# A fused transformer block: the second half's first three tiles are normalised and key-convolved inside the attention loop

**Profile.** The page is one execution under the profiler, slowest core; times in us unless marked ns, Lnnn a source line. Parts: engine busy times, 40 slices in busy tenths (PEclk is TensorE's granted clock), DMA queues, the critical chain, the costliest instruction groups (busy, mean ns, idle before and its releaser), DMA issues.

```text
span 299.6 us, 6582 instructions; the slowest of 8 cores (297.5 to 299.6 us)
## 1 busy us (share of the span) xinstructions
PE 254.9 (85%) x2597; PEld 178.9 (60%) x2597; DVE 188.2 (63%) x454; ACT 141.3 (47%) x325; POOL 65.0 (22%) x69
## 2 busy tenths in 40 slices
PE   0499688989897899899899999997897898998764
PEld 0335446455555576586667767666866454998653
DVE  3615657785753567597955579986558685574444
ACT  1223534644635455659444455555525076844311
POOL 1300130001397000375404000041014100440600
PEclk9999989999999999999999999999799799999955
DMA  4747000000000000000000000000000000000001
GB/s 106 173 102 210 0 2 1 2 0 0 2 0 2 0 4 0 0 2 2 0 2 1 2 3 3 0 2 2 0 0 2 2 3 0 2 0 4 3 2 35
DMA packets 9694, 5.10 MB, mean 17 GB/s; under 512 B 5184, under 2 KB 9152, under 8 KB 9664
## 3 DMA queue, kind: packets, MB, share of 16 engines
q1 hardware_dynamic: 9664, 4.68, 6.4%
HBM read 4.42 MB, written 0.26 MB: 16 GB/s over the span
## 4 chain that ended last, share of the span: by engine, by line
PE 70%; DVE 14%; ACT 9%; issue 4%; DMA 1%; POOL 0%; SPq 0%; ACTq 0%; DVEq 0%
PE ps_all L1598 11%; PE ps_all L1618 10%; PE ps_all L1581 8%; PE ps_all L1344 7%; PE ps_all L1178 6%; PE ps_all L1231 3%; ACT PT L1030 3%; PE ps_all L1420 3%; PE ps_all L1130 2%; ACT Pbuf L1039 2%; PE ps_all L1605 2%; PE ps_all L1649 2%; PE ps_all L1633 1%; PE ps_all L1333 1%; PE ps_all L1257 1%
## 5 line engine op out<-in xcount | busy, mean ns | idle before, releaser
L2215 DVE TENSOR_REDUCE nb<-ps_all 128x1 f32<-128x128 f32 (+7 forms) x64 | 45.3, 751 | 23.0 <-PE ps_all L1605 22.8
L1030 ACT ACTIVATE PT<-ps_all 128x384 f32<-128x384 f32 (+3 forms) x48 | 21.9, 489 | 56.3 <-PE ps_all L1581 56.3
L1618 PE MATMUL ps_all<-PT,V 128*64 128x128 f32 x576 | 38.5, 277 | 11.3 <-ACT PT L1030 11.0
L1039 ACT ACTIVATE Pbuf<-ps_all,nb 128x128 f32<-128x128 f32 (+7 forms) x64 | 46.8, 742 | 1.7 <-DVE nb L2215 1.6
L1581 PE MATMUL ps_all<-ident,Pbuf 128*128 128x128 f32 x288 | 43.9, 279 | 1.7 <-ACT Pbuf L1039 0.9
L1618 PEld LDWEIGHTS ps_all<-PT,V 128*64 128x64 f32 x576 | 31.4, 136 | 18.4 <-issue 17.5
L2099 DVE COPY PT<-ps_all 128x384 f32<-128x384 f32 (+3 forms) x48 | 25.2, 552 | 24.8 <-PE ps_all L1581 24.5
L1598 PE MATMUL ps_all<-K,Qp 64*128 64x512 f32 (+3 forms) x192 | 40.2, 523 | 0.1
L1581 PEld LDWEIGHTS ps_all<-ident,Pbuf 128*128 128x128 f32 x288 | 31.2, 140 | 7.6 <-issue 5.0
L1598 PEld LDWEIGHTS ps_all<-K,Qp 64*128 64x128 f32 x192 | 16.1, 188 | 15.3 <-issue 14.0
L1420 PEld LDWEIGHTS ps_all<-St,Qp 128*128 128x128 f32 x62 | 10.5, 205 | 8.7 <-DVE St L2046 5.8
(11 more groups left out here) (259 smaller groups left out, 453.8 us busy)
## 6 DMA issues: line engine op xcount, KB each, us to landing
taps<-taps_dram SPq DMA_DIRECT2D x1, 768.0 KB, 5.2
X<-in_L_attn_tokens_dram SPq DMA_DIRECT2D x2, 256.0 KB, 3.2
hT<-in_L_ffn_w_dram SPq DMA_DIRECT2D x2, 256.0 KB, 6.0
Tt<-unit_dram SPq DMA_DIRECT2D x2, 256.0 KB, 7.4
kqT<-in_L_attn_wv_dram SPq DMA_DIRECT2D x1, 256.0 KB, 4.3
wq_sb<-in_L_attn_wq_dram SPq DMA_DIRECT2D x1, 256.0 KB, 5.1
wk_sb<-in_L_attn_wk_dram SPq DMA_DIRECT2D x1, 256.0 KB, 6.4
wo_sb<-in_L_attn_wo_dram SPq DMA_DIRECT2D x1, 256.0 KB, 6.4
```

What stands on the lines that cost most here:

```text
L1030: act.activation(turned_weights(p, 1)[:, first * P:last * P], turn_bank(part)[:, 0:(last - first) * P], ACT.Copy).then_inc(S("PTb_copied"), 1)
L1039: act.activation(weights_of(p, hh)[:, 0:W], heads_banks(p, hh)[:, 0:W], ACT.Exp, bias=nb[:, u:u + 1], accum_out=rs[:, u:u + 1]).then_inc(S ...
L1618: ins = pe.matmul(bank(5)[64 * hh:64 * hh + 64, pair * P:(pair + 1) * P], V[:, j, (2 * pair + hh) * E:(2 * pair + hh + 1) * E], turned_wei ...
L2215: v.tensor_reduce(nb[:, u:u + 1], heads_banks(p, hh)[:, 0:W], AX.X, ALU.max, negate=True).then_inc(S("max_ready"), 1)
```

**Timings so far.**

| | before |
|---|---|
| time, median of 3 runs | 301.66 us (300.77 to 302.45) |
| profiled execution: its time, span of the slowest core | 301.44 us, 299.6 us |
| TensorE busy | 254.9 us, 85% of the span |
| VectorE busy | 188.2 us, 63% |
| ScalarE busy | 141.3 us, 47% |
| chain that ended last, by engine | TensorE 70%, VectorE 14%, ScalarE 9%, issue 4% |
| mean granted TensorE clock of the slowest core | 0.960 |

**Computes.**

```python
x = L0_attn_tokens                                  # (4, 1024, 128) float32
xn = _layernorm(x)
x = x + L0_attn(xn) + L0_ffn(xn)                    # 8 heads of 64, causal softmax; a gated ffn
xn = _layernorm(x)
x = x + L1_attn(xn) + L1_ffn(xn)

# L1_attn: a gated delta rule, 4 heads of 32
qkv = x @ W_in; q, k, v = split(qkv)
ctrl = x @ W_ctrl + b_ctrl                          # 4 alpha, 4 beta and 128 output-gate columns
q, k = l2norm(silu(conv4(q))), l2norm(silu(conv4(k))); v = silu(conv4(v))
state = a * (state - b * erase) + b * write         # a scan over the tokens
out = sigmoid(og) * (rmsnorm(state @ q) @ W_out + b_out) * sigmoid(ramp)
# L1_ffn: binarised weights, 128 -> 512 -> 128, gelu
```

**Change tried.**

- In the last loop slots VectorE computes mean, variance and the normalised rows of tiles 4 to 6 (slots 59 and 61 of the half-slot count `k`), ScalarE their root (60), TensorE turns them (63), ScalarE copies them (64), and TensorE does two of the key convolution's four taps on 384 columns (65) and the other two after the last output projection, ahead of `b_y(0, (0,))`.
- Behind the loop only tile 7 is normalised, turned and key-convolved (128 columns), in `after_attention`; sigmoid and silu of the keys are done in the same two parts.
- The 8 columns of alpha and beta are projected with the key's last tile; the 128 gate columns are projected, biased, clamped and passed through their sigmoid later (`l_gates`, `l_out_gates`).
- `b_y(0, (1,))`, `b_zy(0, (1,))`, half of `b_w(0)` and half of the first join on VectorE move behind other work. The value and query convolutions now both stand before the first state step, and the query's turn `f_tokens(1, (0,))` stands ahead of `b_ffn_out`. ScalarE still has the sigmoid of the queries behind the four hidden blocks and a table load.

```diff
@@ -424,6 +443,9 @@
                  "sums": 45, "roots": 45, "norm": 46, "gam": 46, "dec": 47,
                  "keys": {51: 1}, "kk": {52: 0, 53: 1, 54: 2, 55: 3}, "solve": 56}
         SOLVE_COLUMNS = {57: (1, 2, 3), 58: (4, 5, 6), 59: (7, 8), 60: (9, 10), 61: (11, 12), 62: (13,), 64: (14, 15)}
+
+
+        LAST = {"stats": 59, "root": 60, "xn": 61, "turn": 63, "x1T": 64, "conv": 65}
 
 
...
@@ -792,12 +815,16 @@
                 ins.then_inc(S(done), 1)
 
 
+            def l_x1T(x):
+                if x == 1:
+                    act.activation(x1T_last[:, 0:3], x1T[:, CH * P - 3:], ACT.Copy)
+                columns = PART_COLUMNS[x]
+                cp(x, x1T_last[:, 3 + columns.start:3 + columns.stop], bank(6 if x == 2 else 0)[:, 0:columns.stop - columns.start],
+                   "x1T_ready", "xn1_turned")
+
+
...
@@ -916,10 +961,14 @@
 
 
             def front_slot(k):
+                if k == LAST["root"]:
+                    first_root(rstd[:, CH:TILES - 1], ve[:, CH:TILES - 1], rms2[:, CH:TILES - 1], 4)
+                if k == LAST["x1T"]:
+                    l_x1T(1)
                 if k == 64:
                     b_first(0, 0)
                 if k == 65:
-                    b_inverse(0)
+                    b_inverse(0, range(NB - 1))
...
@@ -965,19 +1014,25 @@
 
 
             def after_attention():
-                first_root(rstd[:, CH:], ve[:, CH:], rms2[:, CH:], 4)
-                b_join(0)
-                f_x1T(1)
-                f_sigmoids(1, 0, 6)
+                first_root(rstd[:, TILES - 1:], ve[:, TILES - 1:], rms2[:, TILES - 1:], 5)
+                b_inverse(0, (NB - 1,))
+                l_key_sigmoid(1, (0, 1))
+                l_x1T(2)
+                l_key_sigmoid(1, (2,))
+                b_join(0, (0,))
+                f_sigmoids(1, 3, 3)
+                l_key_sigmoid(2, (0, 1, 2))
+                f_la(1)
                 l_squares(1)
-                f_la(1)
                 f_logs(1)
                 f_gam(1)
+                b_join(0, (1,))
                 f_keys(1, (1,))
-                b_maps(0)
                 b_first(1, 1)
                 f_decay(1, 1)
                 f_sigmoids(1, 6, 3)
+                l_out_gates()
+                b_maps(0)
...
@@ -1201,6 +1256,14 @@
                 wait(s, *names)
 
 
+            def l_xn(x):
+                wait(x, "xn1_ready")
+                tiles = range(CH)[PART_TILES[x]]
+                for i, g in enumerate(tiles):
+                    ins = pe.transpose(bank(6 if x == 2 else 0)[:, i * P:(i + 1) * P], xn1[:, g, :], ident[:, :])
+                ins.then_inc(S("xn1_turned"), 1)
+
+
...
@@ -1221,39 +1284,49 @@
                               start=True, stop=True).then_inc(S(f"qkv{i}_done"), 1)
 
 
+            def l_key_conv(x, those=range(4)):
+                wait(x, "x1T_ready")
+                pe.wait_ge(S("bin_step"), 3)
+                columns = PART_COLUMNS[x]
+                for k in those:
+                    ins = pe.matmul(part_bank(x), taps[:, 1, k, :], x1T_last[:, columns.start + k:columns.stop + k], start=(k == 0), stop=(k == 3))
+                if those[-1] == 3:
+                    ins.then_inc(S("qkv1_done"), 1)
+
...
+            def f_control(s):
                 if s == 0:
                     wait(s, "qkv2_ready")
                     pe.wait_ge(S("R_ready"), 5)
-                    for g in range(CH):
-                        ins = pe.matmul(bank(control_bank(s, 0))[:, g * CTL:(g + 1) * CTL], x1T_of(s)[:, g * P:(g + 1) * P],
-                                        w_ctrl[:, 0:CTL], start=True, stop=True)
-                    ins.then_inc(S("ctrl0_done"), 1)
-                    return
-                for x in halves:
-                    for g in range(2 * x, 2 * x + 2):
-                        ins = pe.matmul(bank(control_bank(s, x))[:, (g % 2) * CT:(g % 2 + 1) * CT], x1T_of(s)[:, g * P:(g + 1) * P],
-                                        w_ctrl[:, :], start=True, stop=True)
-                    ins.then_inc(S(f"ctrl{x}_done"), 1)
+                else:
...
+
+            def l_gates():
+                wait(1, "dec_ready")
+                for g in range(CH):
+                    ins = pe.matmul(bank(control_bank(1, 1))[:, g * P:(g + 1) * P], x1T_of(1)[:, g * P:(g + 1) * P],
+                                    w_ctrl[:, CTL:], start=True, stop=True)
+                ins.then_inc(S("ctrl1_done"), 1)
 
 
...
@@ -1455,6 +1530,10 @@
 
 
             def front_slot(k):
+                if k == LAST["turn"]:
+                    l_xn(1)
+                if k == LAST["conv"]:
+                    l_key_conv(1, (0, 1))
...
@@ -1475,54 +1554,53 @@
 
 
             def after_attention():
+                l_xn(2)
+                f_control(1)
+                l_key_conv(2)
+                b_zy(0, (0,))
+                f_tokens(1, (1,))
+                f_gam(1)
                 b_y(0, (1,))
-                f_xn(1)
-                b_zy(0, (0,))
-                l_conv(1)
-                f_control(1)
-                b_zy(0, (1,))
-                f_tokens(1, (1,))
-                b_w(0, 0)
-                f_gam(1)
+                b_w(0, 0, (0,))
                 f_keys(1, (1,))
                 f_kk(1, range(H1))
-                l_conv(2, (0, 1))
+                b_zy(0, (1,))
+                l_conv(2)
+                f_decay(1)
+                b_w(0, 0, (1,))
+                l_gates()
+                l_conv(0, (0, 1))
                 b_ab(0, 0)
-                l_conv(2, (2, 3))
-                f_decay(1)
+                l_conv(0, (2, 3))
+                f_tokens(1, (2,))
                 b_state(0, 0)
-                l_conv(0, (0,))
+                f_hidden(1, 0)
                 b_state(0, 1)
-                l_conv(0, (1,))
+                f_hidden(1, 1)
                 b_state(0, 2)
-                l_conv(0, (2,))
+                f_hidden(1, 2)
                 b_state(0, 3)
-                f_tokens(1, (2,))
-                l_conv(0, (3,))
+                f_hidden(1, 3)
                 b_state(0, 4)
-                f_hidden(1, 0)
+                f_tokens(1, (0,))
                 b_state(0, 5)
-                f_hidden(1, 1)
+                b_ffn_out(1, 0)
                 b_state(0, 6)
-                f_hidden(1, 2)
+                b_ffn_out(1, 1)
                 b_state(0, 7)
-                f_hidden(1, 3)
+                b_y(1, (0,))
                 b_state(0, 8)
-                b_ffn_out(1, 0)
+                b_y(1, (1,))
                 b_state(0, 9)
-                b_ffn_out(1, 1)
+                b_ffn_out(1, 2)
                 b_state(0, 10)
-                b_ffn_out(1, 2)
+                b_zy(1, (0,))
                 b_state(0, 11)
                 b_ffn_out(1, 3)
-                b_y(1, (0,))
                 b_state(0, 12)
-                f_tokens(1, (0,))
-                b_y(1, (1,))
+                b_zy(1, (1,))
                 b_state(0, 13)
-                b_zy(1, (0,))
                 b_state(0, 14)
-                b_zy(1, (1,))
                 b_state(0, 15)
                 f_keys(1, (0,))
                 b_w(1, 1, (0,))
...
@@ -1675,6 +1753,7 @@
                 if out_of(p) is not None:
                     attention_out(out_of(p))
                 if p == NP + 1:
+                    l_key_conv(1, (2, 3))
                     b_y(0, (0,))
...
@@ -1992,6 +2079,23 @@
                     r = slice(q * SUB, (q + 1) * SUB)
                     ins = v.tensor_copy(Tx[r, half, q * SUB:(q + 1) * SUB], src[r, half, :])
                 ins.then_inc(S(name), 1)
+
+
+            def b_join_rest(s, x):
+                half = slice(x * GH // 2, (x + 1) * GH // 2)
+                spread(Zc[:, 1, :, :], f"Tx{'ab'[x]}_ready", half, range(2, NB))
+
+
+            def b_join_first(s, x):
+                c = "ab"[x]
+                half = slice(x * GH // 2, (x + 1) * GH // 2)
+                wait(s, f"ZY{c}_done")
+                v.tensor_tensor(Zc[:, 1, half, :], Zc[:, 0, half, :], bank(2 + x)[:, 0:256].rearrange("p (g j) -> p g j", g=GH // 2),
+                                ALU.subtract).then_inc(S(f"Z{c}_ready"), 1)
+                wait(s, f"Z{c}_ready")
+                for q in range(2):
+                    r = slice(q * SUB, (q + 1) * SUB)
+                    v.tensor_copy(Tx[r, half, q * SUB:(q + 1) * SUB], Zc[r, 1, half, :])
 
 
...
@@ -2135,6 +2239,11 @@
 
 
             def front_slot(k):
+                if k == LAST["stats"]:
+                    row_moments(3, slice(CH, TILES - 1))
+                if k == LAST["xn"]:
+                    refine_root(rstd[:, CH:TILES - 1], ve[:, CH:TILES - 1], rms2[:, CH:TILES - 1], 4)
+                    f_xn(1, PART_TILES[1])
...
@@ -2238,56 +2347,56 @@
                 extras(2 * p + 1)
 
 
-            row_moments(3, slice(CH, TILES))
-            refine_root(rstd[:, CH:], ve[:, CH:], rms2[:, CH:], 4)
-            f_xn(1)
-            b_join(0, (0,))
```

(180 more changed lines are left out.)

6 lines of the change are left out of this document (1 added, 5 removed).

**Predicted.** TensorE was taken to bound the kernel where the change acts. The terms -2.8 - 1.7 + 1.8 + 4.5 summed to +1.8 us, so 303.5 us, between 298.5 and 307.

**After the run.** New time over old: 1.041, so slower.

| | before | after |
|---|---|---|
| time, median | 302.06 us of 4 runs (300.77 to 302.99) | 314.30 us of 4 runs (313.11 to 316.29) |
| ratio to before, 95% interval | | 1.041 (1.035 to 1.046) |
| span of the slowest core | 299.6 us | 313.2 us |

The changed kernel is slower by 12.2 us, outside the predicted range of 298.5 to 307.

The account below looks back on a forecast made before the run.

Parts of the forecast that it names:

- the wait before the query's turn: Among the state steps, TensorE waits for the query's silu with one state step to do, no ffn outputs: +4.5 us.
- 1.7 us from a clock that stays up: In the 32 join matmuls behind the loop, 1.7 us come back if TensorE's clock stays up.
- 1.8 us for longer loop slots and new hand-offs: Loop's end and behind: moments, normalising, turns cannot all hide; with tile 7's hand-offs and the value's turn, +1.8 us.
- the key convolution leaves the path: Three quarters of the 3.68 us of key convolution behind the loop go into the loop's end: -2.8 us.
- The way to the other side: Second half's system starts 4 to 5 us earlier, joins fill TensorE, new wait replaces old: 298.5 us; faster 0.28.

**Why the prediction was wrong, point by point.**

The kernel was forecast slower, by 1.8 us, and is slower by 12.2 us (302.06 to 314.30). Two waits that the change makes are about 8 of the 12.2 us: without them the kernel took 306.62 us. One of them was forecast, rightly in kind and size. The sum failed because the other was not in it, because it took a gain from TensorE's clock and set no new fall against it, and because the smaller costs were put too low.

- **Main cause of the miss, absent from the sum: a wait for the wrong count.** In each half TensorE makes four join products: Y of the first eight blocks (Ya) and of the other eight (Yb), and from them ZYa and ZYb. They signal through one semaphore with counts fixed as Ya, Yb, ZYa, ZYb. The change makes TensorE issue Ya, ZYa, Yb, ZYb, so VectorE's first join, a subtraction that needs ZYa, was released by Yb, which stands two groups of work later. It idled until Yb was done, 3.8 us after ZYa; the key norm and the second half's system stood behind it, and TensorE then waited 2.75 us for the join, on each of the eight cores 2.74 or 2.75. With nothing but the counts set right the kernel took 309.78 us instead of 314.30, and the stretch from the last scaling of rows in the attention loop to the first state step fell from 42.1 to 38.3 us; with Yb issued first again it took 308.43. The prediction moved the products on paper by what they read and write, and didn't work out which semaphore value each wait stands for. Trainium Architecture — The Big Picture, in the Trainium skill, says under "Inside one NeuronCore" that engines run in parallel and meet only through semaphores; by that rule what releases a reader is the count, not the product it reads, and the trace agrees (subtraction at 226.31, Yb done at 226.27, ZYa done at 222.51).
- **Right in kind and size: the wait before the query's turn.** Forecast 4.5 us, from the last gelu, a table load, the three steps of the sigmoid and the silu. The trace has TensorE idle for 4.63 us on each of the eight cores, and with the turn put back behind the ffn outputs the kernel took 308.70 us, with 4.6 us less from the first state step to the end. That this equals the wait is partly chance, as the lower clock behind the wait is in it: on the slowest cores the first two ffn outputs took 2.06 and 1.55 us there, and 1.16 and 1.14 us with the turn put back. The table load was taken from its row, 1.28 us. "What ACT_TABLE_LOAD costs" in ScalarE: Activation LUTs of the Trainium skill gives the same for the load and adds a drain of about 1.38 us; here the sigmoid's first step began 1.31 us after the end of the gelu (261.12 to 262.43), so no such drain is on the path, and the measurement decides.
- **The two costs together** are 8.2 us on the median core: with both taken away the kernel took 306.62 us, against 302.91 of the kernel before on the same chip.
- **Came where it was forecast, and was lost again elsewhere: 1.7 us from a clock that stays up.** The first two join products, 32 matmuls, were forecast to take about 3.7 us instead of 5.36. They did: 1.87 us for each sixteen on all eight cores (before, three of the cores had had that already). What the sum left out is that the clock would fall later, behind the new waits. ZYa, 1.87 us on every core before, took 2.94 to 3.44 us on seven cores (and 1.87 on all eight again with Yb put into the wait for tile 7's rows), and the sixteen matmuls behind the 2.75 us wait took 2.66 to 3.65. TensorE's granted clock in the slowest core was 0.90 from 220 to 230 us and 0.50, which is 1.2 GHz, from 230 to 240. Part 1 of TensorE: Matmul & The Clock Gate in the Trainium skill tells of just these two levels, 1.2 GHz behind idle time and 2.4 GHz under load; the trace agrees. The mean over the slowest core fell from 0.960 to 0.935. In the stretch from the last scaling of rows to the first state step the clock is not what was lost: the three cores of the kernel before whose clock stayed at 1.00 took 33.0 us there, and two such cores took 40.3 in the run that put back only the query's turn, which leaves all up to the first state step as in the changed kernel. That is 7.3 us, as much as between the medians of all cores (34.9 and 42.1). What part of the whole 12.2 us is the clock was not separated.
- **Too small: 1.8 us for longer loop slots and new hand-offs.** The last loop slots alone took 1.4 us more (22.05 to 23.42 us). The moments and the normalising of three tiles stood on VectorE between the row maxima, and the starts of the maxima went from 7.1 and 6.2 us apart to 7.9 and 7.3. Behind the loop TensorE waited 1.30 us for tile 7's rows, 0.37 for their copy and 1.35 for the value's silu, the last of them now ahead of the first state step; before, it had waited 1.04 us for that silu among the state steps and not at all for the rows. Together this is about 3.4 us. That VectorE's added work stretched the slots is read from the trace; no run took it away. With Yb put ahead of tile 7's turn the wait for the rows went, but one of 0.95 us behind it came, so what the hand-offs cost stays open.
- **About right: the key convolution leaves the path.** Its three-tile part runs in the loop's end and in the 1.12 us for which TensorE had waited for the first half's solved system. The first join matmuls began 3.40 us after the last scaling of rows instead of 3.03, so it costs 0.4 us there, and one tile's convolution (1.14 us) is left behind it where the four tiles had taken 3.68. That is 2.1 us of the forecast 2.8.
- **The way to the other side** was an earlier start of the second half's system, by 4 to 5 us. On the slowest core its input began to be computed at 235.82 us, 24.3 us behind the last scaling of rows; before it was 233.81, 26.0 behind. A lead of 1.7 us was left. With the right counts it began 20.5 us behind the scaling (231.44 less 210.92): the lead did come, 5.5 us of it. The first state step was still 3.4 us later than before (38.27 against 34.89), as the query convolution (3.86 us of matmuls, before between the state steps) and the value's turn now stand ahead of it. With both waits taken away the state steps and what follows gave 2.4 us of this back (52.61 us against 54.96).

**What to carry to other kernels.**

When a reordering moves producers that share one semaphore, write down the value that each wait stands for and the order in which the producers now raise it. One reader is then released by a later product, and loses time; another can be released by an earlier one, and reads too soon unless other waits hold it back. Work that an in-order engine reaches too early costs the wait and, here, a lower clock behind it, so look, for each item moved forward, for the last thing that its input needs on the other engines and for what used to fill that time. Work moved into a loop is not free where an engine of the loop is nearly full: VectorE was busy 94% of the time there, and the slots became 1.4 us longer.

**What the runs showed of the hardware.**

One table load of ScalarE between a gelu and an exponential held it for 1.31 us from the end of one to the start of the next, load included. Sixteen fp32 join matmuls took 1.87 us at a granted clock of 1.00 and 3.65 us where it was 0.50, so the lower clock nearly doubled their time. The cores of one kernel differ in where the clock falls: the same sixteen matmuls took 1.87 us on one core of the changed kernel and 2.94 to 3.44 on the seven others. From 50 to 200 us all eight cores, busy at once, were granted 1.00 in every 10 us, in both kernels.
